# Keeping the residual token by token in a two-layer audio tower: plain fp32 patch embedding, and layer norms by row statistics inside the neighbouring stages

## The chip, the core and the metric

One core of a Trainium2 chip runs the whole program in one launch. The metric is device time in microseconds (us), lower is better. TensorE (PE) multiplies a stationary operand, which a weight load (PEld) brings in, with a moving operand, and writes to PSUM; a matmul of fp32 operands is two records in the trace, each with its own weight load. VectorE (DVE), ScalarE (ACT) and GpSimd (POOL) work beside it, SyncE (SP) issues most DMAs. The engines meet through semaphores.

## The reference

x is 64 batches of 90 channels by 750 samples. 46 patches of 16 samples are embedded to 192 channels, so there are 64 x 46 = 2944 tokens. Two layers follow, each with attention and a mixture of experts, all on a residual h:

```python
h = embed(x)                       # einsum over 90 channels x 16 samples, + bias
h = h + attention0(layernorm(h))   # needs max |layernorm(h)| over all tokens, per channel
h = h + experts0(layernorm(h))     # 4 experts, one chosen per token
h = h + attention1(layernorm(h))
h = h + experts1(layernorm(h))     # 8 experts, two chosen per token, weighted
# layernorm: (h - mean) / sqrt(var + 1e-5) over the 192 channels
```

## The kernel before

The tokens are in G = 8 groups of GT = 368 (8 batches). The residual lies channel by channel in `hT`: two tiles of 96 partitions (channels) by 2944 tokens; `xT` holds the normed tokens in the same way. The stages run one behind the other, each in a block of its own that ends when all its engines are done; inside a block the order on each engine is the order in which its code is written.

- **embed** (L120). PE turns the weights W (L183: the stationary operand is a slice of `tok_w` with a step of 16 elements), ACT and DVE split them into a high and a low part. For each group ACT makes `x_high` (L268) and DVE `x_low` (L241); PE multiplies three pairs of parts (L198: weights stationary, x moving with a step of 16 elements, 96 fp32r matmuls of 368 columns a group). ACT and DVE add the bias into `hT`.
- **layernorm** (L278), four times. PE multiplies `hT` by a matrix of 1/C for the means (L317), DVE subtracts, ACT squares, PE sums the squares (L325), ACT takes roots, DVE inverts and spreads the values on a diagonal, PE copies them to all channels (L330), DVE multiplies into `xT`. Two rounds of four groups.
- **attention0** (L389). It begins with the maximum of `xT` over all tokens (L662), prepares weights, then loops over the groups. Its projection (L592) has the weights stationary; DVE adds the result to `hT` (L771).
- **experts** twice: *route* copies a group of `xT` to `ffn_staged` (L1451), PE makes scores (L1389) and turns the tokens into rows (L1395); in the second layer `hT` is staged and turned too. ACT stores the rows. Then DVE decides (from L1474), POOL scatters the rows to memory with indirect DMAs (L1373). *run_experts* works tile by tile. *gather* fetches the results with indirect DMAs (L1785); for the first layer PE turns them back (L1799) and DVE adds them to `hT` (L1810); for the second, DVE mixes and SP stores (L1819, L1826).
- **clear_semaphores** (L66), once, between the layers: a block of its own in which POOL clears all semaphores used so far.
- **attention1** (L813): 8 groups of mixed heads; the end adds into `hT` (L1120, L1123).

## Time and profile before

| | us |
|---|---|
| runs shown | 2159.18, 2172.93, 2175.07 |
| median | 2172.93 |
| the profiled execution: span from first to last instruction | 2157.5 |
| busy in the span: PE, DVE, ACT, POOL | 1867.8, 990.2, 619.7, 179.1 |

The page gives no time of the profiled execution but its span; the runs lie 1.7 to 17.6 us above it. The stages follow one another, so the span can be cut at the ends of the stages: embed ends at 269.4, the first layer norm at 308.2, attention0 at 653.5, its layer norm and the routing up to the first decision at 724.0; the first gather begins at 939.2 and attention1 at 1020.7; that ends at 1647.8, and the second routing's first decision is at 1726.2. In a row of the trace the tile names stand with the result first; "x12" is a count, and the bracket says how long the engine sat idle and who released it.

### The profile page before, as it was taken

To read this page: it belongs to the slowest core of one execution; us is meant where nothing else is said; L and a number is where in the kernel's file an instruction comes from. 1 tells how busy PE (TensorE), PEld (TensorE's weight loads), DVE (VectorE), ACT (ScalarE), POOL (GpSimd) and SP (SyncE) were. 2 spreads that over 40 slices of the span, in tenths; PEclk is the share of its full clock that TensorE was granted. 3 is DMA by queue.
4 is the path that set the end of the run, shared out by engine and by line. 5 is a ranking of instruction groups with operands and counts; after the bars stand their busy time and mean duration, and the time that the engine had idled before them with its cause. 6 is when DMAs were issued, how large, how long until landed. Compare 5 with 4: busy or idle time off the path is not lost. (4 is left out here: it accounts for less than half of the span.)

```text
span 2157.5 us, 28681 instructions
## 1 busy us (share of the span) xinstructions
PE 1867.8 (87%) x9483; PEld 1281.6 (59%) x9484; DVE 990.2 (46%) x2020; ACT 619.7 (29%) x920; POOL 179.1 (8%) x239
## 2 busy tenths in 40 slices
PE   5999978999998469957899999999997809999991
PEld 4888745666655447735555555555555806777771
DVE  4222064555544212224486778677766332222223
ACT  2222032232222012202165556555652201111110
POOL 1000000000000210040000000000000043000045
PEclk9999976878866579966899999999997558999996
DMA  5322000000001411110000000000000772111123
GB/s 139 79 61 57 0 11 1 0 0 0 0 0 38 125 40 31 33 50 9 0 1 1 0 0 0 0 0 0 0 0 0 182 233 69 32 33 33 33 71 88
DMA packets 70370, 78.15 MB, mean 36 GB/s; under 512 B 6836, under 2 KB 59767, under 8 KB 70330
## 3 DMA queue, kind: packets, MB, share of 16 engines
q1 hardware_dynamic: 63420, 64.10, 11.2%
q0 software_dynamic: 6912, 13.58, 2.1%
q8 instruction: 20, 0.33, 0.1%
q14 instruction: 18, 0.15, 0.0%
HBM read 47.87 MB, written 29.79 MB: 36 GB/s over the span
## 5 line engine op out<-in xcount | busy, mean ns | idle before, releaser
L927 PE MATMUL a_ps_ring<-a_kmix,a_q_masked 102*92 102x368 f32 x768 | 253.7, 475 | 14.5 <-ACT a_kmix L1014 8.1
L1676 PE MATMUL ffn_ps_hid<-ffn_w,ffn_xt 96*128 (+1 forms) x632 | 224.6, 498 | 0.6 <-issue 0.6
L1087 DVE SCALAR_TENSOR_TENSOR a_mid<-a_maps,a_conv_wide,a_mid 92x368 f32<-92x368 f32 x336 | 200.9, 598 | 11.9
L1726 ACT ACTIVATE ffn_hid<-ffn_ps_hid 128x768 f32<-128x768 f32 x79 | 64.1, 811 | 453.9 <-PE ffn_ps_hid L1676 453.9
L927 PEld LDWEIGHTS a_ps_ring<-a_kmix,a_q_masked 102*92 102x92 f32 x768 | 116.8, 159 | 118.4 <-issue 33.0
L1044 ACT ACTIVATE a_maps<-a_ps_ring 92x736 f32<-92x736 f32 x192 | 149.7, 780 | 118.0 <-PE a_ps_ring L927 118.0
L1693 PE MATMUL ffn_ps_y<-ffn_w,ffn_hidT 128*128 x948 | 167.2, 326 | 2.5 <-DVE ffn_hidT L1738 2.5
L902 PE MATMUL a_ps_ring<-xT,a_kmixT 96*96 (+3 forms) x512 | 164.9, 473 | 0.0
L1676 PEld LDWEIGHTS ffn_ps_hid<-ffn_w,ffn_xt 96*128 96x128 f32 (+1 forms) x632 | 116.8, 195 | 68.4 <-issue 7.2
L1693 PEld LDWEIGHTS ffn_ps_y<-ffn_w,ffn_hidT 128*128 128x128 f32 x948 | 152.2, 190 | 3.5 <-issue 3.0
L1734 DVE COPY ffn_xt<-ffn_ps_x_turned 96x256 f32<-96x256 f32 x79 | 33.2, 420 | 212.9 <-PE ffn_ps_x_turned L1664 212.9
L902 PEld LDWEIGHTS a_ps_ring<-xT,a_kmixT 96*96 96x96 f32 (+1 forms) x512 | 81.4, 162 | 71.4 <-ACT a_qT L1008 0.8
L1030 ACT ACTIVATE a_fine<-a_mid,a_conv_wide 92x368 f32<-92x368 f32 x192 | 117.0, 682 | 3.7 <-DVE a_mid L1087 3.7
L1664 PE MATMUL ffn_ps_x_turned<-ident,ffn_x_tile 128*96 128x128 f32 x158 | 31.2, 279 | 90.3 <-DMA ffn_x_tile<-ffn_sorted_x 89.3
L1743 DVE COPY ffn_y<-ffn_ps_y 128x192 f32<-128x192 f32 x79 | 28.3, 358 | 171.5 <-PE ffn_ps_y L1696 171.5
L1738 DVE COPY ffn_hidT<-ffn_ps_hid_turned 128x768 f32<-128x768 f32 x79 | 75.7, 958 | 45.3 <-PE ffn_ps_hid_turned L1684 45.3
L198 PE MATMUL tok_y<-x_low,tok_wT_high 96*96 96x368 f32 x256 | 81.4, 489 | 10.8 <-DVE x_low L241 10.8
L1664 PEld LDWEIGHTS ffn_ps_x_turned<-ident,ffn_x_tile 128*96 128x96 f32 x158 | 19.8, 128 | 117.0 <-issue 105.1
L538 PE MATMUL a_ring<-a_kT,a_q_masked 96*92 96x46 f32 x768 | 82.3, 287 | 7.8 <-DVE hT L771 4.5
L538 PEld LDWEIGHTS a_ring<-a_kT,a_q_masked 96*92 96x92 f32 x768 | 80.0, 192 | 14.5 <-DVE hT L771 7.4
L1103 DVE SCALAR_TENSOR_TENSOR a_amap<-a_fine,a_conv_wide,a_amap 92x368 f32<-92x368 f32 x144 | 86.1, 598 | 5.1
L638 ACT ACTIVATE a_pT<-a_turn 46x276 f32<-46x276 f32 x128 | 49.1, 392 | 119.7 <-PE a_turn L552 119.7
(237 smaller groups left out, 2715.8 us busy)
## 6 DMA issues: line engine op xcount, KB each, us to landing
x_half<-in_x SPq DMA_DIRECT2D x16, 1035.0 KB, 7.9
ffn_x_tile<-ffn_sorted_x SPq DMA_DIRECT2D x79, 96.0 KB, 1.9
ffn_sorted_y<-ffn_y SPq DMA_DIRECT2D x79, 96.0 KB, 1.6
ffn_sorted_x<-zeros SPq DMA_DIRECT2D x1, 5088.0 KB, 18.6
ffn_sorted_y<-zeros SPq DMA_DIRECT2D x1, 5088.0 KB, 21.0
ffn_w<-in_L_ffn_W SPq DMA_DIRECT2D x2, 2304.0 KB
ffn_w<-in_L_ffn_W SPq DMA_DIRECT2D x8, 576.0 KB
ffn_sorted_x<-zeros SPq DMA_DIRECT2D x1, 2496.0 KB, 10.3
```

Of the source, the lines that this page charges most:

```text
L198: mm = pe.matmul(psY[s][k][0:rows, 0:GT], w[:, p, cols], x[:, :, p:N * PATCH:PATCH], start=(n == 0 and p == 0), stop=(n == 2 and p == PATC ...
L538: mm = pe.matmul(ring[s][0:NN, j, N * pr:N * pr + N], qm[:, pr // 3, pr % 3, b, :], kT[:, pr // 3, N * b:N * b + N], start=True, stop=True)
L902: mm = pe.matmul(ring[job % 2][0:CA, j, 0:GT], kmixT[k][0:r, o, CA * m:CA * m + CA], xT[k][0:r, bass.ds(i * GT, GT)], start=(k == 0), stop ...
L927: mm = pe.matmul(ring[job % 2][0:NN, j, 0:O1 * N], qm[:, p // 3, p % 3, b, :], kmix[:, p // 3, b, :, :], start=True, stop=True)
L1030: act.activation(fine[p % 2][:, j, :], mid[p % 2][:, :, :].rearrange("m b n -> m (b n)"), ACT.Relu, bias=const(p, B3 + j), scale=const(p, ...
L1044: act.activation(maps[p % 2][:, 2 * bb:2 * bb + 2, :, :].rearrange("m j o n -> m j (o n)"), ring[job % 2][0:NN, :, 0:O1 * N], ACT.Relu).th ...
L1087: ins = dve.scalar_tensor_tensor(out=mid[p % 2][:, :, :], in0=m[:, :, o, :], scalar=const(p, W2 + o), in1=mid[p % 2][:, :, :], op0=ALU.mul ...
L1103: ins = dve.scalar_tensor_tensor(out=out, in0=f[:, j, :], scalar=const(p, W4 + j), in1=out, op0=ALU.mult, op1=ALU.add)
L1676: mm = pe.matmul(psH[s][:, half, 0:F // 2], xt[s][0:r, k, :], w1[k][0:r, :, :].rearrange("c e f -> c (e f)")[:, bass.ds(e * F + half * (F ...
L1693: pe.matmul(psY[:, s, 0:C], hidT[:, q, :], w2[:, :, :, :].rearrange("p e q c -> p (e q c)")[:, bass.ds(e * (FC * C) + q * C, C)], start=(q ...
L1726: act.activation(hid[s][:, :].rearrange("p (a f) -> p a f", a=2), psH[s][:, :, 0:F // 2], func).then_inc(h_kept[s], 1)
L1738: dve.tensor_copy(hidT[:, :, :].rearrange("f (a q) p -> f a (q p)", a=2), psT[:, :, 0:384]).then_inc(t_kept[s], 1)
```

## The change

The residual is now `h` [128, 24, 192]: 24 tiles of tokens (three a group, of 128, 128 and 112 rows), with the channels along the free dimension. `self.both` holds the normed tokens by channel for the two attentions, as `xT` did.

- embed: no split. x is loaded for a whole group in three slots, a slice of it (90 x 128, step 16) is stationary and the weights (90 x 192 fp32) move: 16 matmuls a tile, 384 in all, unrolled. For each tile DVE adds the bias, takes `bn_stats` and `bn_aggr`, ACT the root, DVE the inverse and the normed rows, PE turns them (two transposes), ACT stores them in `both`. DVE takes each group's maximum there, so attention0 only reduces 8 values.
- The four layer norm blocks are gone: norm 1 is in embed, norms 2 and 4 are in route (which turns the normed rows for the scores and needs no turning of x or h back to rows), norm 3 is in `gather_norm`, which also starts the loads of attention1's weights on SP.
- attention0's projection has the tokens stationary and the weights moving. attention1 writes its output to `mixed` by channel; the second route turns it and adds it to `h`.
- The semaphores are cleared by POOL inside route.

The core of the diff:

```diff
+    def norm_stats(self, dve, j, src, stat, mv, stat_made, mv_made):
+
+        r = ROWS[j % Q3]
+        dve.bn_stats(stat[0:r, j % 4, :], src).then_inc(stat_made, 1)
+
+        def second():
+            dve.wait_ge(stat_made, j + 1)
+            dve.bn_aggr(mv[0:r, j, :], stat[0:r, j % 4, :]).then_inc(mv_made, 1)
+
+        return second
...
-                        parts = ((wT_high, low[s]), (wT_low, high[s]), (wT_high, high[s]))
...
+                    if j >= YB:
+                        pe.wait_ge(y_kept, j - YB + 1)
+                    for p in range(PATCH):
+                        at = 128 * PATCH * q + p
+                        mm = pe.matmul(psY[j % YB][0:r, 0:C], xs[s][0:CH, at:at + PATCH * (r - 1) + 1:PATCH], wT[0:CH, p, :],
+                                       start=(p == 0), stop=(p == PATCH - 1))
+                    mm.then_inc(y_done, 1)
...
+                for j in range(RT + LAG):
+                    if j < RT:
+                        tile(j)
+                    if j >= LAG:
+                        turn(j - LAG)
...
-                        for k in range(2):
-                            r = CA + k
-                            mm = pe.matmul(ring[s][0:CA, 0, 0:GT], wT[k][0:r, 3, CA * m:CA * m + CA], oT[0:r, k, :],
-                                           start=(k == 0), stop=(k == 1))
+                        for q in ((0, 1), (2,))[m]:
+                            for k in range(2):
+                                r = CA + k
+                                mm = pe.matmul(ring[s][0:ROWS[q], q % 2, 0:C], oT[0:r, k, 128 * q:128 * q + ROWS[q]], wT[k][0:r, 3, :],
+                                               start=(k == 0), stop=(k == 1))
...
-                for k in range(2):
-                    dve.tensor_reduce(gmax[:, k:k + 1], xT[k][0:CA, :], AX.X, ALU.max, apply_absolute_value=True)\
-                       .then_inc(maxed, 1)
+                dve.tensor_reduce(gmax[:, :], self.gmax[:, :, :], AX.X, ALU.max).then_inc(maxed, 2)
...
+                self.clear_semaphores(pool)
                 pool.wait_ge(cleared, 16)
...
+                for j in range(RT + LAG):
+                    if last and j < RT:
+                        turn_mixed(j)
+                    if 2 <= j < RT + 2:
+                        turn(j - 2)
+                    if j >= LAG:
+                        scores(j - LAG)
...
+                for j in range(RT + 1):
+                    r = ROWS[j % Q3]
+                    if last and j < RT:
+                        dve.wait_ge(mixed_turned, j + 1)
+                        dve.tensor_tensor(h[0:r, j, :], h[0:r, j, :], psM[j % 2][0:r, 0:C], ALU.add).then_inc(h_made, 1)
+                    if j >= 1:
+                        invert(j - 1)
+                    if j < RT:
+                        if last:
+                            dve.wait_ge(h_made, j + 1)
+                        aggregate = self.norm_stats(dve, j, h[0:r, j, :], stat, mv, stat_made, mv_made)
+                    if j >= 1:
+                        normalise(j - 1)
+                    if j < RT:
+                        aggregate()
...
-        t.layernorm("norm2")
-        t.experts("ffn0", ["L0_ffn_gate_w", "L0_ffn_gate_b", "L0_ffn_gate_center", "L0_ffn_w1", "L0_ffn_b1", "L0_ffn_w2",
-                           "L0_ffn_b2"], TILES0, last=False)
-        t.clear_semaphores()
```

In the code, a tile's loop on ACT is: root of tile j, then the copy of tile j-2 out of PSUM; `gather_norm` has the same loop on DVE as route, with an add of the gathered rows to `h` at its head.

On PE, in embed, the loop over pairs of groups was (x_low, x_high: parts of x; tok_wT: turned weights):

```order
L198 MATMUL tok_y<-x_low,tok_wT_high 96x368 x32
L198 MATMUL tok_y<-x_high,tok_wT_low 96x368 x32
L198 MATMUL tok_y<-x_high,tok_wT_high 96x368 x32
L188 REGISTER_ALU
L188 COMPARE_AND_BRANCH
```

and is now, from the third tile on (x_group: a slot of x; tok_xn: normed rows):

```order
L204 MATMUL tok_y<-tok_wT,x_group 112x192 x16
L204 MATMUL tok_y<-tok_wT,x_group 128x192 x16
L214 MATMUL tok_psT<-ident,tok_xn 96x128 x2
L204 MATMUL tok_y<-tok_wT,x_group 128x192 x16
L214 MATMUL tok_psT<-ident,tok_xn 96x128 x2
```

Sixteen matmuls of 192 columns and the two transposes of the tile three before alternate; nothing is split.

On DVE, in the second route, the loop before staged two groups of tokens and kept scores:

```order
L1457 COPY ffn_score<-ffn_ps_scores 128x16
L1458 ISA
L1458 COPY ffn_score<-ffn_ps_scores 112x8
L1451 ISA
L1451 COPY ffn_staged_0<-xT 96x368
L1451 REGISTER_ALU
L1451 COPY ffn_staged_0<-xT 96x368
L1451 REGISTER_ALU
L1451 COPY ffn_staged_1<-hT 96x368
L1451 REGISTER_ALU
L1451 COPY ffn_staged_1<-hT 96x368
```

and one tile of the loop now is:

```order
L1392 TENSOR_TENSOR h<-h,ffn_ps_mixed 128x192
L1374 RECIPROCAL ffn_inv<-ffn_dev 128x1
L125 BN_STATS ffn_stat<-h 128x6
L1379 TENSOR_SCALAR ffn_x_rows<-h,ffn_mv,ffn_inv 128x192
L129 BN_AGGR ffn_mv<-ffn_stat 128x2
```

The staging copies are gone; the residual add and the norm, which stood in stages ahead of it, are in the loop, five instructions a tile.

On POOL, between the first gather and attention1, there stood:

```order
L1785 DMA ffn_got<-ffn_sorted_y,ffn_pos 112x192
L1764 UNCONDITIONAL_BRANCH
L69 UNCONDITIONAL_BRANCH
L72 ISA x124
L68 UNCONDITIONAL_BRANCH
L362 UNCONDITIONAL_BRANCH
L365 MEMSET norm_diag 32x368 x4
```

and the clears (L72) now stand in the first route, ahead of the scatter:

```order
L1261 IOTA ffn_e_int 128x4
L1262 IOTA ffn_t_int 128x26
L1263 MEMSET ffn_score 128x96
L1267 MEMSET ffn_norm_xt 1x128 x3
L72 ISA x54
L1276 DMA ffn_sorted_x<-ffn_x_rows,ffn_pos 3328x192 x24
```

with 58 more at the same place of the second route: what was a block of its own now runs while DVE norms the tiles.

## Rows read from the trace of the kernel before

**Rows 1.** Busy time by stage: start:end, length, PE, PEld, DVE, ACT, POOL, clock, DMA, GB/s.

```profile
28.80:269.40 240.60, 239.95 (x768) 195.26 (x768) 49.86 (x22) 40.40 (x22) 0.00 (x0) 1.00 0.26 60
269.40:308.20 38.80, 36.40 (x176) 24.55 (x176) 21.07 (x49) 13.34 (x21) 1.45 (x5) 0.78 0.00 0
308.20:326.10 17.90, 3.03 (x16) 2.39 (x17) 15.31 (x24) 3.15 (x5) 3.62 (x9) 0.54 0.14 33
326.10:653.50 327.40, 310.22 (x2368) 201.40 (x2368) 167.50 (x344) 87.42 (x184) 6.95 (x16) 0.79 0.00 0
653.50:724.00 70.50, 63.90 (x320) 51.39 (x320) 28.45 (x83) 18.52 (x35) 2.53 (x9) 0.60 0.39 104
939.20:1020.70 81.50, 50.40 (x224) 30.93 (x224) 31.87 (x96) 13.31 (x20) 24.24 (x29) 0.58 0.13 34
1020.70:1647.80 627.10, 592.11 (x2833) 350.87 (x2833) 444.79 (x900) 330.73 (x480) 9.83 (x19) 0.97 0.00 0
1647.80:1726.20 78.40, 71.60 (x368) 58.85 (x368) 32.77 (x99) 19.36 (x47) 2.64 (x9) 0.61 0.49 126
```

**Rows 2.** Timeline of PE at the start: start, length, engine, line, result<-operands, count, [idle].

```profile
8.19 1.49 PE L183 MATMUL tok_psT<-ident,tok_w 96*90 96x96 f32 x8 [8.19 <-DMA tok_w<-in_L_tok_W]
...
28.82 1.52 PE L198 MATMUL tok_y<-x_low,tok_wT_high 96*96 96x368 f32 x4 [10.76 <-DVE x_low L241]
```

**Rows 3.** The page's DMA issues: count, size of one, us from issue to landing.

```profile
x_half<-in_x SPq DMA_DIRECT2D x16, 1035.0 KB, 7.9
```

**Rows 4.** The page's costliest groups, embed's first third: busy us, mean ns | idle.

```profile
L198 PE MATMUL tok_y<-x_low,tok_wT_high 96*96 96x368 f32 x256 | 81.4, 489 | 10.8 <-DVE x_low L241 10.8
```

**Rows 5.** Timeline of PE in the second layer's experts, three pieces that follow each other.

```profile
2086.81 0.38 PE L1664 MATMUL ffn_ps_x_turned<-ident,ffn_x_tile 128*96 128x128 f32 x2
2087.03 2.11 PE L1693 MATMUL ffn_ps_y<-ffn_w,ffn_hidT 128*128 x12
2089.08 0.59 PE L1696 MATMUL ffn_ps_y<-ffn_b,ones 1*128 x2
```

**Rows 6.** Groups by line, weight loads of a strided and of a contiguous operand.

```profile
L183 PEld LDWEIGHTS tok_psT<-ident,tok_w 96*90 96x90 f32 x32 | 4.6, 185 | 12.8 <-POOL row_valid L114 7.8 <-DVE tok_wT_low L231 4.8
...
L386 PEld LDWEIGHTS a_turn<-ident,a_w_nat 96*96 96x96 f32 x16 | 2.4, 193 | 8.0 <-DMA a_w_nat<-in_L_attn_proj_weight 6.8 <-DVE a_wT L667 1.2
```

**Rows 7.** Timeline of DVE and ACT in the second route's decisions.

```profile
1727.75 0.36 DVE L1478 TENSOR_TENSOR ffn_pick<-ffn_code,ffn_e_code 128x192 f32<-128x192 f32 x1
...
1731.54 0.22 ACT L1420 ACTIVATE ffn_weight<-ffn_best 128x24 f32<-128x24 f32 x1 [3.62 <-DVEq L1488]
1731.79 0.18 DVE L1490 TENSOR_SCALAR ffn_best<-ffn_weight 128x24 f32<-128x24 f32 x1 [0.35 <-ACT ffn_weight L1420]
```

**Rows 8.** Groups by line: small matmuls of both routes, and a DVE operation with column scalars.

```profile
L1389 PE MATMUL ffn_ps_scores<-ffn_gate,ffn_staged 96*128 96x4 f32 (+3 forms) x192 | 40.4, 342 | 10.7 <-DVE ffn_staged L1451 10.7
...
L712 DVE TENSOR_SCALAR a_q_masked<-a_qT,head_mask 96x368 f32<-96x368 f32 x96 | 31.5, 402 | 1.2 <-DVE a_kT L705 0.8
```

**Rows 9.** Timeline of the first gather (first and last group) and of the second gather's start.

```profile
944.31 1.84 PE L1799 MATMUL ffn_back<-ident,ffn_got 128*96 128x128 f32 x6 [8.36 <-DMA ffn_got<-ffn_sorted_y,ffn_pos]
...
970.59 1.84 PE L1799 MATMUL ffn_back<-ident,ffn_got 128*96 128x128 f32 x6 [1.80 <-DMA ffn_got<-ffn_sorted_y,ffn_pos]
...
2114.97 7.99 DVE L1819 SCALAR_TENSOR_TENSOR ffn_x_rows<-ffn_x_rows,ffn_weight,ffn_h_rows 128x192 f32<-128x192 f32 x24 [2.11 <-PEq L1566]
...
2117.84 5.94 POOL L1785 DMA_INDIRECT ffn_got<-ffn_sorted_y,ffn_pos  x1 [0.30 <-issue]
```

**Rows 10.** Timeline of DVE in attention0: the residual add of three groups in a row.

```profile
428.48 0.97 DVE L771 TENSOR_TENSOR hT<-hT,a_ring 96x368 f32 x2
...
462.15 0.97 DVE L771 TENSOR_TENSOR hT<-hT,a_ring 96x368 f32 x2
...
505.38 0.98 DVE L771 TENSOR_TENSOR hT<-hT,a_ring 96x368 f32 x2
```

**Rows 11.** Timeline of DVE at the start of attention0: the maximum over all tokens.

```profile
308.21 6.34 DVE L662 TENSOR_REDUCE a_gmax<-xT 96x1 f32<-96x2944 f32 x2 [0.32 <-PEq L285]
```

More of the change, by code:

```diff
@@ L202, in over_groups @@
[L202 to L214 removed]
+                for i in range(2):
+                    pe.wait_ge(wT_made[i], PATCH // 4)
@@ L246, in keep @@
-                def keep(i, s):
-                    dve.wait_ge(y_done[s], i + 2)
-                    dve.tensor_scalar(hT[1][0:CB, bass.ds((i * 2 + s) * GT, GT)], psY[s][1][0:CB, 0:GT],
-                                      bias[0:CB, 1:2], None, ALU.add).then_inc(y_kept_dve[s], 1)
-                over_groups(dve, split, keep)
+                for k in range(1, PATCH // 2, 2):
+                    dve.wait_ge(turned, k + 1)
+                    dve.tensor_copy(four(k), psT[1][0:CH, 0:384]).then_inc(wT_made[1], 1)
@@ new lines, in _, with keep @@
+                    act.activation(four(k), psT[0][0:CH, 0:384], ACT.Copy).then_inc(wT_made[0], 1)
+                act.wait_ge(const_made, CONSTANTS)
+                def keep(j):
+                    g, q = j // Q3, j % Q3
+                    at, r = GT * g + 128 * q, ROWS[q]
+                    act.wait_ge(x_turned, j + 1)
+                    act.activation(self.both[0:CA, :, at:at + r], psT[j % 2][0:CA, 0:256].rearrange("c (k p) -> c k p", k=2)[:, :, 0:r],
+                                   ACT.Copy).then_inc(x_kept, 1)
@@ L383, in turn_blocks @@
+                for j in range(RT + 2):
+                    if j < RT:
+                        r = ROWS[j % Q3]
+                        act.wait_ge(mv_made, j + 1)
+                        act.activation(dev[0:r, j:j + 1], mv[0:r, j, 1:2], ACT.Sqrt, bias=self.eps[0:r, 0:1]).then_inc(rooted, 1)
+                    if j >= 2:
+                        keep(j - 2)
     def turn_blocks(self, pe, bank, src, cols):
@@ L1315, in route @@
             psS = [ps(f"scores{s}", [128, 512]) for s in range(2)]
-            psR = [ps(f"rows{u}", [128, 2, 512]) for u in range(2)]
+            psT = [ps(f"turned{u}", [128, 512]) for u in range(2)]
+            psM = [ps(f"mixed{u}", [128, 512]) for u in range(2)] if last else None
             psP, psC = ps("before", [128, 512]), ps("counts", [128, 512])
@@ new lines, in scores @@
+                def scores(j):
+                    g, q = j // Q3, j % Q3
+                    pe.wait_ge(x_kept, j + 1)
+                    if q == 0 and g >= 2:
+                        pe.wait_ge(score_kept, g - 1)
+                    for k in range(2):
+                        mm = pe.matmul(psS[g % 2][0:ROWS[q], E * q:E * q + E], xt[j % 3][0:CA + k, k, 0:ROWS[q]], gw[k][0:CA + k, :],
+                                       start=(k == 0), stop=(k == 1))
+                    mm.then_inc(scored, 1)
@@ new lines, in _ @@
+            @block.sync
+            def _(sp):
+                load_next(sp)
+            @block.tensor
+            def _(pe):
+                for j in range(RT):
+                    r = ROWS[j % Q3]
+                    pe.wait_ge(normed, j + 1)
+                    if j >= 2:
+                        pe.wait_ge(x_kept, j - 1)
+                    for k in range(2):
+                        mm = pe.transpose(psT[j % 2][0:CA, 128 * k:128 * k + r], xn[j % 2][0:r, CA * k:CA * k + CA], self.ident[0:r, 0:r])
+                    mm.then_inc(x_turned, 1)
@@ new lines, in _, with invert, normalise @@
+            @block.vector
+            def _(dve):
+                def invert(j):
+                    r = ROWS[j % Q3]
+                    dve.wait_ge(rooted, j + 1)
+                    dve.reciprocal(inv[0:r, j:j + 1], dev[0:r, j:j + 1]).then_inc(inverted, 1)
+                def normalise(j):
+                    r = ROWS[j % Q3]
+                    dve.wait_ge(inverted, j + 1)
+                    if j >= 2:
+                        dve.wait_ge(x_turned, j - 1)
+                    dve.tensor_scalar(xn[j % 2][0:r, :], h[0:r, j, :], mv[0:r, j, 0:1], inv[0:r, j:j + 1], ALU.subtract, ALU.mult)\
+                       .then_inc(normed, 1)
+                for j in range(RT + 1):
+                    r = ROWS[j % Q3]
+                    if j < RT:
```

589 lines of the change are left out of this document (245 added, 344 removed).

## The prediction

> **What bounds the kernel now.** I first read the table of busy time by stage [rows 1]. The reader is to see there that PE is busy for nearly the whole of each stage that the change touches: 239.95 of 240.60 us of embed's products, 36.40 of the 38.80 us of the first layer norm, 63.90 of the 70.50 us of the second norm with its routing, 71.60 of the 78.40 us of the fourth with its. The two attentions and the expert stages are PE's too. So a stage gets shorter where PE gets less to do or where the stage is folded into another, and the table's lengths are what there is to win: 308.2 us up to the end of the first norm, 70.5, 81.5 and 78.4 us at the other three places, 539 us in all. Then I read the rows that price what replaces them [rows 2 to 9], and the loop of attention0, whose pace varies [rows 10].
>
> **Embed with the first norm.** Removed are the splits, 768 fp32r matmuls of 368 columns, and the norm block. One such matmul takes 81.4 / 256 = 0.318 us [rows 4]. Added are 384 plain fp32 matmuls (24 tiles by 16), each two records, so again 768 records, but of 192 columns with 128 stationary ones. The experts run this very shape, at the full clock: twelve records begin at 2087.03 and the next piece at 2089.08 [rows 5], 2.05 / 12 = 0.171 us each. Bounds: 0.166 us if fp32 went by columns as in embed now (0.318 x 192 / 368), and 0.318 us if a narrower matmul saved nothing. I take 0.171, the same shape: 768 x 0.171 = 131.3 us. The two transposes of a tile cost 2087.03 - 2086.81 = 0.22 us [rows 5]; 21 pairs lie between products: 4.6 us.
>
> What differs from the experts' rows is that x is read as the stationary operand with a step of 16 elements. That is in the trace: the weights are turned from slices with the same step, 4.6 us for 32 loads of 90 columns, 0.144 us each, and contiguous slices of 96 columns take 2.4 / 16 = 0.150 us [rows 6]. So the step costs nothing here, and a load of 0.15 us fits beside a product of 0.17.
>
> The start: W lands at 8.19 as now [rows 2]. Eight sets of four transposes follow, 1.49 us a pair of sets [rows 2]; ACT and DVE each copy one set of a pair, about 0.56 us (estimate: 0.36 us for 192 columns and 0.18 for 24 [rows 7] make 1.07 ns a column, so 384 take 0.57). Four times 2.05 us: products begin at 16.4 instead of 28.82, since no x need be split. The first half of x, queued behind W, is there by 8.2 + 7.9 = 16.1 [rows 3]. Later halves come two a group, 15.8 us, under 3 x (32 x 0.171 + 0.22) = 17.1 us of products; if that cover were gone, embed would go at the loads' 126 us plus their start, not much longer. A tile's row statistics (1.5 us of DVE, below, and under 1 us of ACT) lie beside 5.7 us of products. After the last product one tile's chain is left: add, statistics, root, inverse, normed rows, transposes, copy, a group's maximum, some ten steps of about half a microsecond: 5 us, and 1 us for the block's end. Sum: 16.4 + 131.3 + 4.6 + 6 = 158.3 us where 308.2 stood: **-149.9**.
>
> **One tile of the new loops.** On DVE: inverse and bn_aggr are tiny (0.18 us [rows 7] plus about 0.03 between operations: 0.21 each). bn_stats is not in the trace; its input is 128 x 192, for which a tensor operation takes 0.36 [rows 7]. Bounds: 0.2 (192 columns at 1.07 ns without any start) and 0.72 (two passes); I take 0.39 with the gap, since it reads one tensor once. The normed rows use column scalars; 368 columns of that take 31.5 / 96 = 0.33 [rows 8], I take 0.28 for 192. The root on ACT costs DVE a round trip, 0.35 us idle in the like case [rows 7]. Without an add at its head (route of layer 0): 0.35 + 0.42 + 0.39 + 0.28 = 1.44 us. With the add (0.39, during which the root comes): 1.48 us.
>
> **Norm 2 in the first route.** 5.4 us before the first tile, as now (PE idles 10.7 us over both routes until the first staged tokens [rows 8]), 24 x 1.44 = 34.6, and 3.5 us for the last tile's way through PE, ACT and the scores: 43.5 for 70.5 us: **-27.0**. PE has four small matmuls and two transposes a tile, 6 x 40.4 / 192 = 1.26 us at the clock that these routes have now [rows 8], just below DVE's pace.
>
> **Gather, clears and norm 3.** The first group is there at 944.31, 5.1 us after the start; the last at 970.59, so POOL issues a tile in 26.28 / 21 = 1.25 us [rows 9]. DVE with 1.48 is slower: 5.1 + 35.5 + 3.5 + 1 = 45.1 for 81.5 us [rows 1]: **-36.4**. The clears (124 on POOL) go to two places where POOL waits for the decisions anyway, behind 35 us of tiles; without that cover they would cost a few us each. SP's loads for attention1 start earlier and are done long before it.
>
> A cost stands against this. While DVE ran 24 operations on two SBUF tensors without a break, POOL's indirect DMA took 5.94 us and ended only after them [rows 9], and the new loop has such an add per tile. The Trainium skill ("SBUF — State Buffer", section "SBUF: two separate sides") says that GpSimd cannot write descriptors while DVE holds the port that they share; the trace agrees, with this 5.94 us. If each POOL issue waited for the add and the normed rows of a tile, it would take 1.25 + 0.39 + 0.28 = 1.92 us, and the stage 24 x 0.44 = 10.6 us more. I take nothing for it, as DVE has breaks here, and keep it in the first rival.
>
> **Norm 4 in the second route.** PE has two more transposes, 8 x 0.21 = 1.68 us a tile, and the loop now goes round: normed rows, turn, scores, turn of the next `mixed` tile, add. At that clock I take 1.8 us: 5.4 + 43.2 + 3.5 = 52.1 for 78.4 us: **-26.3**. Bounds 1.48 (DVE) and 2.2.
>
> **Attention0.** The maximum (6.34 us of DVE [rows 11]) goes, but the weights are loaded and turned meanwhile; I take nothing, at best -6. The projection has 12 records of 192 columns for 8 of 368: 2.05 for 2.54 us, eight times: **-4**. attention1 swaps one DVE operation for another of the same shape: nothing.
>
> **Sum.** -149.9 - 27.0 - 36.4 - 26.3 - 4 = -243.6 us on the span of 2157.5: 1913.9. The runs lie 1.7 to 17.6 us above that span; with the middle, 9 us, the forecast is 1923 us, about 250 us below the median of 2172.93.
>
> **Rivals.**
> - *The tile loops go by latency*, 2.2 us a tile in all three (a slower bn_stats, waits between DVE, ACT and PE, POOL held up): + 18.2 + 17.3 + 9.6 = 45 us, 1968. For it: bn_stats is unseen. Chance 0.15.
> - *Attention0's pace shifts.* Its adds are 33.7 and then 43.2 us apart [rows 10] for the same work, at a mean granted clock of 0.79 [rows 1], between the 1.2 and 2.4 GHz levels. Seven loops all at the one or the other, against the mean of 38.45: -33 or +33 us, 1890 or 1956. The change shortens each loop a little, which may change where the clock falls. 0.08 each.
> - *The step of 16 costs the weight load twice the time*, 0.29 us, and the loads become embed's bound: 768 x (0.288 - 0.171) = 90 us, 2013. Against it: [rows 6], where the step shows nothing. 0.04. The Trainium skill ("SBUF — State Buffer", section "Door 1: The DMA port swizzle") speaks for this one: an access that crosses to a new 16-byte line pays a penalty, and here each element does; it gives no price.
> - *Slower than before:* a strided load that also does not hide behind the product before it. From a price of 0.171 + 243.6 / 768 = 0.49 us for load and product the whole gain is gone; at 0.55 the time is 2214. Against it: PE and PEld overlap in embed now, 239.95 and 195.26 us busy in 240.60 [rows 1]. 0.01.
>
> That leaves 0.64 for the forecast, whose own range is 1898 to 1952. The range 1888 to 1968 takes in the first two rivals. A measurement of this kernel can tell about 1% from no change; the cases give 0.97 for faster by more, 0.01 within 1% (a load and product of 0.46 to 0.52), 0.02 slower.
>
> **What would show it.** Right: embed's products at about 0.17 us a record from 16 us on, PE at the full clock there, attention0 beginning near 158; 43, 45 and 52 us at the other three places; POOL's gather at 1.25 us a tile. Wrong: records of 0.29 us or more in embed with PEld as busy as PE; gaps on DVE in the tile loops before the inverse or the add; POOL issues of 1.9 us; attention0's groups all at one of its two paces.

## The result, and the profile after

The changed kernel takes **2025.34 us** (median of four runs, 2023.31 to 2026.14) against 2172.98 for the kernel before, measured beside it: ratio 0.932, 95% interval 0.929 to 0.935. That is 148 us faster. The forecast was 1923, with a range of 1888 to 1968, so it was wrong: 100 us of the expected gain are missing. The profiled execution has a span of 2023.3 us where the sum gave 1913.9, and the difference of 109.4 us is what has to be found.

Busy time by stage in the changed kernel, in the columns of [rows 1]:

```profile
15.00:271.60 256.60, 255.93 (x814) 249.71 (x814) 32.16 (x127) 16.73 (x48) 0.00 (x0) 1.00 0.25 59
...
274.10:291.20 17.10, 3.03 (x16) 2.33 (x17) 9.32 (x23) 3.15 (x5) 3.63 (x9) 1.00 0.13 35
291.20:637.30 346.10, 329.28 (x2400) 227.01 (x2400) 166.52 (x344) 87.49 (x184) 6.96 (x16) 0.73 0.00 0
637.30:671.50 34.20, 28.40 (x144) 25.68 (x144) 20.91 (x116) 14.81 (x49) 0.86 (x6) 0.54 0.80 215
...
886.80:924.50 37.70, 15.44 (x48) 5.69 (x48) 26.79 (x120) 13.98 (x49) 23.74 (x24) 0.50 0.25 72
...
1549.90:1596.30 46.40, 39.43 (x192) 33.62 (x192) 30.99 (x146) 14.79 (x49) 0.96 (x6) 0.50 0.99 264
```

| stage, us | before | forecast | after | after minus forecast |
|---|---|---|---|---|
| up to the end of embed and norm 1 | 308.2 | 158.3 | 274.1 | +115.8 |
| attention0 with its preamble | 345.3 | 341.3 | 363.2 | +21.9 |
| norm 2 and route 0, to the first decision | 70.5 | 43.5 | 34.2 | -9.3 |
| gather 0 and norm 3 | 81.5 | 45.1 | 37.7 | -7.4 |
| attention1 | 627.1 | 627.1 | 625.4 | -1.7 |
| norm 4 and route 1 | 78.4 | 52.1 | 46.4 | -5.7 |
| the rest (decisions, experts, last gather) | 646.5 | 646.5 | 642.3 | -4.2 |

So embed lost 116 us against the forecast, attention0 lost 22, and the three tile loops gave 22 more than expected. Embed's records and the experts' of the same shape, from the table of lines with shapes kept apart (busy us, mean ns of one):

```profile
L204 PE MATMUL tok_y<-tok_wT,x_group 90*128 90x192 f32 x512 | 167.2, 527 | 0.7 <-issue 0.7
L204 PEld LDWEIGHTS tok_y<-tok_wT,x_group 90*128 90x128 f32 x512 | 162.5, 335 | 1.1 <-ACT tok_wT L273 1.0
...
L1628 PE MATMUL ffn_ps_y<-ffn_w,ffn_hidT 128*128 x948 | 168.6, 328 | 2.5 <-DVE ffn_hidT L1673 2.5
...
L1628 PEld LDWEIGHTS ffn_ps_y<-ffn_w,ffn_hidT 128*128 128x128 f32 x948 | 153.3, 191 | 3.5 <-issue 3.0
```

A record costs 167.2 / 512 = 0.327 us in embed (with the turns taken out 0.320), 0.178 in the experts; a load 0.335 against 0.191. PEld is as busy as PE (249.71 of 255.93 us). That is what my third rival promised, the step of 16 that doubles the load, and its time, 2013, is near. The experiments show that it was nevertheless the wrong cause.

### The profile page after: what moved, and what is told of

It is laid out like the page before. It is cut to its first block and busy times, and to the rows that moved or that the text cites. A ratio compares the mean times of both kernels' runs of the same rounds, so it can differ in the third digit from the quotient of the medians.

```text
span 2023.3 us, 26658 instructions
## 1 busy us (share of the span) xinstructions
PE 1762.0 (87%) x8859; PEld 1260.2 (62%) x8860; DVE 912.6 (45%) x2163; ACT 567.1 (28%) x963; POOL 174.1 (9%) x224
## 5 line engine op out<-in xcount | busy, mean ns | idle before, releaser
L204 PE MATMUL tok_y<-tok_wT,x_group 90*128 90x192 f32 (+1 forms) x768 | 250.4, 527 | 0.7 <-issue 0.7
L204 PEld LDWEIGHTS tok_y<-tok_wT,x_group 90*128 90x128 f32 (+1 forms) x768 | 241.0, 327 | 3.8 <-ACT tok_wT L273 1.0
L254 DVE TENSOR_TENSOR h<-tok_y,tok_bias 128x192 f32<-128x192 f32 (+1 forms) x24 | 8.6, 358 | 224.1 <-PE tok_y L204 224.1
L447 PE MATMUL a_ring<-a_kT,a_q_masked 96*92 96x46 f32 x768 | 93.3, 309 | 9.5 <-DVE h L680 6.2
L447 PEld LDWEIGHTS a_ring<-a_kT,a_q_masked 96*92 96x92 f32 x768 | 91.0, 214 | 14.2 <-issue 7.4
```

What stands on the lines that cost most here:

```text
L204: mm = pe.matmul(psY[j % YB][0:r, 0:C], xs[s][0:CH, at:at + PATCH * (r - 1) + 1:PATCH], wT[0:CH, p, :], start=(p == 0), stop=(p == PATCH - 1))
L447: mm = pe.matmul(ring[s][0:NN, j, N * pr:N * pr + N], qm[:, pr // 3, pr % 3, b, :], kT[:, pr // 3, N * b:N * b + N], start=True, stop=True)
```

## Experiments

| run | time, us | attention0 loop, us | what it is |
|---|---|---|---|
| changed kernel | 2025.3 | 345.7 | |
| e1_contig | 2031.8 | 350.7 | contiguous slices, which hold other tokens |
| e2_steps | 2087.5 | 351.9 | ladder of steps, and added probes |
| e3_add_early | 2000.7 | 308.3 | attention0's adds earlier |
| e4_flat | 2028.8 | 345.0 | x copied so that slices are contiguous |
| e5_bursts | 2051.7 | 344.9 | bursts and pauses in embed |
| e6_warm | 1948.9 | 345.6 | one burst ahead of embed's products |
| e7_pad96 | 1958.6 | 346.0 | 96 rows, six of zeros |
| e8_bursts2 | 2146.1 | 355.6 | five kinds of burst, each after a pause |
| e9_flat_warm | 1912.0 | 351.9 | e4 and e6 together |
| e10_best | 1876.5 | 310.4 | e4, e7's rows and e3 together |
| e11_before_warm | 2171.3 | 326.8 | the kernel before with a burst |
| e12_warm_steps | 1936.4 | 337.9 | e2's ladder behind e6's burst |

The loop is counted in the profiled execution, from its first projection record to the start of its last add (326.8 in the kernel before). With the changed kernel's order of attention0 it lies between 337.9 and 355.6. The times of e3, e4, e6 and e9 are medians of four runs, that of e10 of six; the other experiments have a single run.

### Is it the step? e1_contig, e2_steps, e4_flat

```
- xs[s][0:CH, at:at + PATCH * (r - 1) + 1:PATCH]   # at = 128 * PATCH * q + p
+ xs[s][0:CH, at:at + r]                           # e1: at = 128 * PATCH * q + r * p
+ xs[s][0:CH, at:at + step * (r - 1) + 1:step]     # e2: step = (1, 2, 3, 4, 6, 8, 12, 16)[g]
+ flat[g % 2][0:CH, p, 128 * q:128 * q + r]        # e4: flat copied from xs by ACT and DVE, "c (t p) -> c p t"
```

> The changed kernel, but the stationary slices of embed's products are contiguous runs of the x tile instead of every 16th element (so the wrong tokens meet the right weights; the same number of matmuls of the same shape). In the changed kernel a record of embed takes 0.33 us and embed's products end at 269. Theory 1, the step of 16 makes the weight load the bound: a load of 128 columns falls from 0.333 to about 0.19 us, records to 0.171 us, the products end near 15 + 131 + 5 = 151, and the time falls by 118 us, from 2025 to about 1907. Theory 2, something else holds the records at 0.33 (plain fp32 against 16 changing moving slices, the copies beside it, PSUM): no change, 2025. Attention0 then starts 118 us earlier with nothing in it changed: if its slower loop (346 us, 327 before) comes from its own edit, it stays within 5 us; if it comes from where it stands in the run, it moves.

> The changed kernel, but the step of the stationary slices differs by group: 1, 2, 3, 4, 6, 8, 12, 16 elements for groups 0 to 7 (the wrong tokens in all but the last), and behind embed's last product six added sets of 16 matmuls whose result nobody reads, with a contiguous stationary slice of 96 columns and the x tile as the moving operand: 128 columns at steps 1, 2, 4, 8, 16, and 368 columns at step 16. A group takes 31.8 us at step 16 now. Theory 1a, each element outside the line of 16 bytes of the one before costs: step 1 17 us, step 2 about 22 to 24, step 3 about 28, and steps 4 to 16 all 31.8. Theory 1b, the price grows with the distance: steps 2 to 4 near 17 to 20, 8 about 24, 16 31.8. Theory 1c, a bank or alignment of 64 bytes: 16 alone dear, 3, 6 and 12 near 17. The moving sets: if a moving operand pays for the step as a stationary one does (2.6 ns a column), 128 columns take 0.11 to 0.12 us a record at step 1 and 0.33 at 16; if only the weight load pays, all five sets of 128 columns are alike and the set of 368 takes 0.32 us a record.

> The changed kernel with one more step in embed: ACT copies each group's first half of x, DVE its second, into a tile in which the tokens of one patch element lie side by side, and PE loads its stationary slices from there, contiguous. Added: 16 copies of 90 x 2944 (about 1.7 to 3.2 us each), beside 16 us of products per group; at the start the first copy lies on the path, 2 to 3 us. Theory 1 (the step makes the load the bound): products at 0.171 us a record, embed ends near 272 - 118 + 3 = 157, time 2025 - 115 = 1910, which is about what was forecast for the change itself. Theory 2 (something else holds the records): time 2025 or a few us more. A rival to the gain: copies that read with a step of 16 take 6 us or more each and become the bound, 8 x 12 us on two engines still under the products, but the norm's chain behind them late: 1915 to 1930.

Measured: e1's embed has the same pace, 320 records in 100 us, and takes 2031.8 us; e4 gains nothing, 2028.8. In e2 the steps make no difference at all. PE's timeline (start, length, engine, line, operands, count; the three tiles are of steps 2, 12 and 16, the last two rows are probes with 128 moving columns at steps 1 and 16):

```profile
56.05 10.45 PE L205 MATMUL tok_y<-tok_wT,x_group 90*128 90x192 f32 x32
...
226.64 10.44 PE L205 MATMUL tok_y<-tok_wT,x_group 90*112 90x192 f32 x32
...
237.25 10.47 PE L205 MATMUL tok_y<-tok_wT,x_group 90*128 90x192 f32 x32
...
272.26 7.14 PE L226 MATMUL tok_psT<-x_group,tok_wT 90*96 90x128 f32 x32 [0.44 <-ACT xT L295]
...
300.77 7.15 PE L234 MATMUL tok_psT<-x_group,tok_wT 90*96 90x128 f32 x32
```

A tile takes 10.24 us from its start to the turn behind it, at every step and whether 128 or 112 columns are loaded. A load that bounds would show the 112. It is the moving columns that are slow: 0.320 us for 192, 7.0 / 32 = 0.219 for 128, that is 1.7 ns a column. Theory 1 of all three runs fell. (The probes with moving steps of 4 and 8 took 7.29 and 7.45 us from start to start, against 6.94 at step 1 and 6.97 at 16: a step in the moving operand cost up to 7% here.) The same stretch of the changed kernel shows what else is slow (PE's timeline, a turn and a tile):

```profile
56.09 0.63 PE L214 MATMUL tok_psT<-ident,tok_xn 128*96 128x128 f32 x2
56.51 10.44 PE L204 MATMUL tok_y<-tok_wT,x_group 90*128 90x192 f32 x32
```

Two transposes take 56.51 - 56.09 = 0.42 us; in the experts two of the same shape take 0.22 [rows 5]. Everything on PE in embed runs at half the rate. The granted clock has two levels, 1.2 and 2.4 GHz, and the pace is that of the lower, while the column of the clock says 1.00 from the first instruction on.

### What brings the clock up? e5_bursts

Added in embed: pauses of PE (it waits for three clears by POOL) and bursts such as

```
+ for n in range(16):
+     pe.matmul(psB[0:96, 0:368], w_nat[0:96, 0, 96 * (n % 8):96 * (n % 8) + 96],
+               w_nat[0:96, 1, 8 * n:8 * n + 368], start=True, stop=True)
```

> The changed kernel with bursts of other matmuls among embed's products, whose results nobody reads, and two pauses of PE. What the first four runs left open: embed's records take 0.320 us at any step of the slices and for 112 or 128 loaded columns; its pairs of transposes take 0.43 us there and 0.22 in the experts, so embed runs at half the rate, though the column of granted clock says 1.00 from the start; the pace doubles some microseconds into attention0. The bursts: A, ahead of W's turning, 16 fp32 matmuls (32 records) with 96 rows and 96 columns loaded and 368 moving; tiles 0 to 7; a pause of PE of 10 us or more, made by POOL; tiles 8 to 11; burst B, as A, without a pause; tiles 12 to 15; a second pause and burst C, as A; tiles 16 to 19; burst D, 16 matmuls of 128 rows and 128 columns loaded and 384 moving; tiles 20 to 23. At the low rate a record of 368 takes 0.62 us, at the high 0.31; embed's own records 0.32 and 0.16 to 0.17. Theory K (90 busy rows are too few for the high clock): bursts B and C, perhaps only D, turn fast within microseconds, and the tiles behind stay fast or fall back. Theory S (the start of a program holds the low clock until PE has paused for long): burst A stays slow all through, tiles 8 to 11 turn fast behind the first pause. Theory E (only what comes after embed's block brings the clock up): all bursts and tiles slow. If A turns fast and the tiles behind stay fast, embed ends far earlier.

PE's timeline (L190 is burst A, L197 W's turning, L231 burst B, L213 the tiles; in brackets the idle time ahead):

```profile
8.07 13.41 PE L190 MATMUL burst<-tok_w 96*96 96x368 f32 x32 [8.07 <-DMA tok_w<-in_L_tok_W]
...
21.32 0.82 PE L197 MATMUL tok_psT<-ident,tok_w 96*90 96x96 f32 x8
...
26.47 40.52 PE L213 MATMUL tok_y<-tok_wT,x_group 90*128 90x192 f32 x128 [0.69 <-ACT tok_wT L294]
...
120.45 10.59 PE L213 MATMUL tok_y<-tok_wT,x_group 90*112 90x192 f32 x32 [10.39 <-POOL scratch L182]
...
163.18 12.63 PE L231 MATMUL burst<-tok_w 96*96 96x368 f32 x32
175.64 7.15 PE L213 MATMUL tok_y<-tok_wT,x_group 90*128 90x192 f32 x32
...
182.85 7.26 PE L213 MATMUL tok_y<-tok_wT,x_group 90*128 90x192 f32 x32
```

Burst A turned fast (32 records at the low rate would be 19.9 us, they took 13.4), so the start of a program does not hold the clock: theory S fell. Behind A came W's turning, and the tiles fell back. From then on the column shows what the pace shows: 0.50 from 29 us to 168, at the same 10.24 us a tile for which the changed kernel's column said 1.00. One stretch of it (columns as in [rows 1]):

```profile
40.00:44.00 4.00, 4.00 (x14) 4.00 (x13) 0.00 (x0) 0.00 (x0) 0.00 (x0) 0.50 0.00 0
```

The pause did nothing. Burst B, in the middle of gapless products, turned fast, and the products behind it stayed fast: 7.0 us a tile of 128 columns instead of 10.24.

### Which property counts? e8_bursts2, e7_pad96

> The changed kernel with a pause of PE of some 10 us ahead of tiles 4, 8, 12, 16 and 20, each followed by a burst of 32 fp32 records or more whose results nobody reads, each at first at the low rate. Ahead of tile 4: 90 rows, 96 columns loaded, 368 moving. Of 8: 96 rows, six of them zero, the same columns. Of 12: 96 rows, 368 moving at a step of 7 elements. Of 16: embed's own shape but 96 rows: 128 columns loaded, 192 moving (64 records). Of 20: embed's own shape with 90 rows and contiguous operands. Records of 368 take 0.62 us at the low and 0.31 at the high rate, of 192 columns 0.32 and about 0.17. Theory R (the number of rows decides): the bursts ahead of 4 and 20 stay slow to their end, those ahead of 12 and 16 turn fast; the one ahead of 8 tells whether zero rows count. Theory L (loads of 128 columns for 192 moving ones are too little work): those ahead of 16 and 20 stay slow and 4 turns fast. Theory V (the step of the operands decides): the one ahead of 12 stays slow, 4, 8, 16 and 20 turn fast. Tiles behind a fast burst stay fast.

PE's timeline, the five bursts and one tile behind the second:

```profile
66.93 19.94 PE L230 MATMUL tok_burst<-tok_w 90*96 90x368 f32 x32 [10.39 <-POOL scratch L183]
...
139.90 13.33 PE L234 MATMUL tok_burst<-pad 96*96 96x368 f32 x32 [10.39 <-POOL scratch L183]
153.06 6.34 PE L212 MATMUL tok_y<-tok_wT,x_group 90*112 90x192 f32 x32
...
191.34 21.28 PE L238 MATMUL tok_burst<-tok_w 96*96 96x368 f32 x32 [10.62 <-POOL scratch L183]
...
265.64 14.11 PE L241 MATMUL tok_burst<-tok_w 96*128 96x192 f32 x64 [10.39 <-POOL scratch L183]
...
318.71 20.85 PE L244 MATMUL tok_burst<-tok_w 90*128 90x192 f32 x64 [10.59 <-POOL scratch L183]
```

90 rows stay slow in both shapes (19.94 / 32 = 0.62 us a record of 368 columns, 20.85 / 64 = 0.326 of 192). 96 rows turn fast in both shapes, and six rows of zeros count as rows. 96 rows whose moving operand has a step of 7 stay slow (21.28). So two of the three theories hold a part: the number of rows that the instruction names, and a step in the moving operand. Two things stay open. Only 90 and 96 rows were set against each other, so nothing says what a number between them or below 90 would do. And the records with the step of 7 were also slower at the low rate, 0.66 us against 0.62, so whether the step itself or that pace kept the clock down isn't shown.

> The changed kernel with embed's products over 96 rows instead of 90, rows 90 to 95 of x and of W zero (DVE clears them ahead of the loads); the same number of matmuls, steps and columns. Theory 1, what counts for the clock is the rows that an instruction names: the products raise the clock themselves within some microseconds of their start, embed ends near 195, time 2025 - 75 = 1950. Theory 2, zero rows or something else than the rows (the columns loaded, the step, the operands' values) decide: no rise, embed as long as now plus the 3 to 6 us by which x comes later: 2028 to 2031. The kernel before had 96 rows with six of zeros in embed, in fp32r, and stayed at the low rate there too, which speaks for theory 2.

```
- xs[s][0:CH, at:at + PATCH * (r - 1) + 1:PATCH], wT[0:CH, p, :]
+ xs[s][0:96, at:at + PATCH * (r - 1) + 1:PATCH], wT[0:96, p, :]    # rows 90 to 95 cleared by DVE
```

PE's timeline, the first four tiles:

```profile
30.77 29.21 PE L209 MATMUL tok_y<-tok_wT,x_group 96*128 96x192 f32 x128 [0.69 <-issue]
```

Measured: 1958.6 us. The first four tiles take 29.2 us together (41.3 in the changed kernel), the others 7.1 and 6.2 each: theory 1, by six rows of zeros alone, although clearing them held W's turning back to 22.8 us.

### The clock alone, then the step again: e6_warm, e9_flat_warm, e12_warm_steps

e6 has a burst of 12 matmuls between W's turning and the first product; e9 has it and e4's copies; e12 has it and e2's ladder.

> The changed kernel with 12 added fp32 matmuls (24 records, 96 rows and 96 columns loaded, 368 moving, results unread) between W's turning and embed's first product. In the run with bursts such a burst brought the clock up in about 5 us, and the products right behind bursts B and C stayed at the high rate (7.1 us a tile of 128 columns, 6.25 of 112, with 0.2 for the turn), while those behind burst A, with W's turning between, fell back. Theory 1, embed's products can hold the high clock but not raise it: the burst costs about 10 us and the records go from 0.320 to 0.213 us, 768 x 0.107 = 82 us less, so embed ends near 199 instead of 271 and the time is 2025 - 72 = 1953, with some 20 us to either side from attention0's clock. Theory 2, the products fall back within some microseconds as behind burst A: 2025 + 9 = 2034.

> The changed kernel with both the burst of 12 matmuls ahead of embed's first product and the copies of x that make the stationary slices contiguous. Theory 1, at the high clock the step of 16 does cost the weight load (0.313 us a load of 128 columns behind bursts B and C, 0.191 in the experts) and the load is what bounds the record: 0.213 falls to 0.171 us, 768 x 0.042 = 32 us less than with the burst alone, embed ends near 170, time 1953 - 32 = 1921. Theory 2, the step costs nothing there either, and 0.213 is held by something else: as the burst alone, 1953 to 1956.

Measured: e6 1948.9 us, ratio to before 0.901 (0.898 to 0.905), with embed's products at the high rate from 25 to 192 us; e9 1912.0 us, 0.884 (0.880 to 0.888). Both as their first theories said, within 4 and 9 us. The stretch of embed's products in e6 (columns as in [rows 1]):

```profile
25.20:192.00 166.80, 166.80 (x804) 166.10 (x803) 30.43 (x119) 15.51 (x44) 0.00 (x0) 1.00 0.33 78
```

From the tables of lines, e6 and then e9:

```profile
L208 PE MATMUL tok_y<-tok_wT,x_group 90*128 90x192 f32 x512 | 116.1, 385 | 0.0
L208 PEld LDWEIGHTS tok_y<-tok_wT,x_group 90*128 90x128 f32 x512 | 114.2, 313 | 0.2
```

```profile
L220 PE MATMUL tok_y<-tok_wT,x_flat 90*128 90x192 f32 x512 | 85.8, 326 | 0.0
L220 PEld LDWEIGHTS tok_y<-tok_wT,x_flat 90*128 90x128 f32 x512 | 83.0, 190 | 0.3
```

At the high rate the load with the step takes 0.313 us instead of 0.190 and is the bound: with the step PE's busy time is 116.1 + 51.2 us over embed's 768 records, without it 85.8 + 42.9, 39 us less. At the low rate the same step cost nothing, since the product beside it took 0.320 anyway.

> The run with the burst ahead of embed's products, but the step of the stationary slices differs by group, 1, 2, 3, 4, 6, 8, 12 and 16 elements for groups 0 to 7 (the wrong tokens in all but the last): the ladder of the second run again, now at the high clock, where it could not show before. Known at the high clock: 0.163 us a record of 128 or 112 loaded columns at step 1, and 0.222 us (128 columns) or 0.195 (112) at step 16, 7.1 us against 5.2 a tile. Theory of lines: an element that lies in another line of 16 bytes than the one before it costs, wherever it lies: step 1 5.2 us a tile, steps 4 to 16 all 7.1, steps 2 and 3 between or hidden behind the products at 5.2. Theory of distance: the price grows with the step, 4 at about 5.6, 8 at about 6.1. Theory of the 64-byte stride: 16 alone at 7.1, steps 3, 6 and 12 at 5.2. Time near 1940.

PE's timeline, one tile of 128 columns each of steps 2, 3, 4, 6, 8, 12 and 16:

```profile
46.23 5.37 PE L209 MATMUL tok_y<-tok_wT,x_group 90*128 90x192 f32 x32
...
57.05 5.83 PE L209 MATMUL tok_y<-tok_wT,x_group 90*128 90x192 f32 x32
...
74.25 7.70 PE L209 MATMUL tok_y<-tok_wT,x_group 90*128 90x192 f32 x32
...
96.56 7.37 PE L209 MATMUL tok_y<-tok_wT,x_group 90*128 90x192 f32 x32
...
117.92 7.90 PE L209 MATMUL tok_y<-tok_wT,x_group 90*128 90x192 f32 x32
...
140.77 8.81 PE L209 MATMUL tok_y<-tok_wT,x_group 90*128 90x192 f32 x32
...
166.27 7.29 PE L209 MATMUL tok_y<-tok_wT,x_group 90*128 90x192 f32 x32
```

Steps 1 and 2 are alike (the first four tiles, three of step 1 and one of 2, take 5.2 us each), 3 costs a little, and the jump lies between 3 and 4 elements, that is between 12 and 16 bytes. Above it 8 and 12 are somewhat dearer than 4, 6 and 16, in no order of distance. The theory of lines fits best, though it doesn't say why step 12 takes 8.81 us and step 16 only 7.29.

### The kernel before: e11_before_warm

> The kernel before with one addition: a burst of 24 fp32 matmuls (48 records, 96 rows and columns, 368 moving, results unread) between W's turning and embed's first product. Its embed ran 768 fp32r records of 368 columns, moving at a step of 16, at 0.313 us each; a step of 7 in the moving operand kept a burst of 96 rows from raising the clock. If embed of before stood at the low rate too, and its products hold the high rate once it is there, records fall to about 0.16 to 0.25 us, the stage loses 50 to 120 us less 15 for the burst, and the time goes from 2171 to 2065 to 2135. If products whose moving operand has a step cannot hold the clock either, the time is 2171 + 15 = 2186, and if 0.313 was the high rate for fp32r, the same 2186 with the clock's column at 1.00 throughout embed.

Measured: 2171.3 us in one run, where the kernel before took 2159.8 beside it: nothing is won. Busy time by stretch of this run (columns as in [rows 1]):

```profile
40.00:100.00 60.00, 59.17 (x190) 48.08 (x191) 14.06 (x6) 10.97 (x5) 0.00 (x0) 0.51 0.44 101
100.00:200.00 100.00, 100.00 (x322) 81.44 (x322) 27.50 (x12) 22.63 (x12) 0.00 (x0) 0.50 0.29 67
```

This is embed at 322 records in 100 us, the pace of the kernel before (0.313 us each), now with 0.50 in the clock's column. The kernel before ran its embed at the low rate too, and the 1.00 of [rows 1] there is what the column shows ahead of its first change. Whether products with a step in the moving operand could hold the high rate stays open: PE waited 3.9 us for x between the burst and the products, and the clock fell there.

### Attention0: e3_add_early, and all together: e10_best

```
  shift(i + 1, 0); shift(i + 1, 1)
- normalise(i + 1, 0)
  for m in range(2):
+     if more and m == 1: normalise(i + 1, 0)
...
- pe.wait_ge(p_made[0], i * 2 + 1)               # PE: ahead of all of scores(i, 2)
+ scores(i, 2, (p_made[0], i * 2 + 1))           # PE: ahead of its last matmul only
```

> The changed kernel, with attention0's order at a group's end altered: DVE adds the first projection before it normalises the next group's first scores, and PE waits for those normalised scores at the last matmul of the next scores instead of at the first. In the changed kernel PE idles 0.3 and then 1.2 us there (0.4 and 0.6 in the kernel before), and the granted clock falls from 1.00 to 0.50 at every group's end (before: at two of three). Theory 1, those idle stretches bring the clock down: with about 0.3 us left the clock stays up through more groups' ends, the loop goes from 346 to 327 or less (at best, at the pace of 33.7 us a group, near 290), and the time from 2025 to 2006 or less. Theory 2, the projection's own form (12 records of 192 columns with 128 columns loaded each) or the clock's own course makes the loop longer: within 4 us of 346, time 2021 to 2026.

PE's timeline at one group's end, in the kernel before, in the changed kernel and then in e3:

```profile
389.85 2.34 PE L538 MATMUL a_ring<-a_kT,a_q_masked 96*92 96x46 f32 x24 [0.62 <-DVE hT L771]
```

```profile
390.18 1.55 PE L502 MATMUL a_ring<-a_wT,a_oT 96*128 96x192 f32 x8
392.03 0.91 PE L502 MATMUL a_ring<-a_wT,a_oT 96*112 96x192 f32 x4 [0.30 <-DVE a_shifted L634]
394.15 3.85 PE L447 MATMUL a_ring<-a_kT,a_q_masked 96*92 96x46 f32 x24 [1.22 <-DVE h L680]
```

```profile
385.82 1.14 PE L503 MATMUL a_ring<-a_wT,a_oT 97*128 97x192 f32 x6
387.26 0.91 PE L503 MATMUL a_ring<-a_wT,a_oT 96*112 96x192 f32 x4 [0.29 <-DVE a_shifted L635]
388.00 2.10 PE L449 MATMUL a_ring<-a_kT,a_q_masked 96*92 96x46 f32 x24
```

In the changed kernel the second projection has four short records, so PE reaches its wait for DVE's add earlier than before and stands idle 1.22 us (0.62 in the kernel before). The same 24 records then take 3.85 us: the clock has fallen, as it does at every group's end there. In e3 the wait is gone, they take 2.10, and three groups in a row follow at 32.3, 32.3 and 34.2 us instead of 39 to 49. The loop takes 308.3 us in the profile, 37 less than in the changed kernel and 19 less than before the change, as theory 1 said. Two groups of that loop still take 44.7 and 42.5 us: the clock falls at some ends even so. The runs took 1990, 1991, 2011 and 2011 us, at a mean granted clock of 0.89 in the faster two and 0.88 in the others; the profile is of one of the faster two, and the 2011 lie outside theory 1's "2006 or less". The two halves of the edit, DVE's order and PE's wait, weren't run apart.

> All three corrections at once: x made contiguous for the stationary slices by copies on ACT and DVE; embed's products over 96 rows, six of them zero (cleared by DVE and POOL beside the loads), which in earlier runs brought the clock up without a burst; and attention0's first add ahead of the next normalising, which shortens PE's idle stretches at a group's end. Theory (the three causes are separate and add up): against the run with burst and copies (1912) the burst's 10 us go and some 3 to 5 us of products at the low rate come, and the loop of attention0 goes from about 346 to 311 to 332 us: 1912 - 6 - 24 = 1882, between 1870 and 1900. Rival 1: the zeros delay W's turning or the first copy, and the start loses what the burst cost: 1888. Rival 2: attention0's clock depends on where in the run the loop starts more than on its idle stretches, and the early add brings nothing here: 1906.

Measured: **1876.5 us** (1873.9 to 1881.7), ratio 0.867 (0.864 to 0.871): 283 us faster than the kernel before and 149 faster than the changed one. Its loop takes 310.4 us. The sum holds within 6 us, but not term by term, and that is luck. The first product waits 5.0 us for ACT's copy, as in e4 (4.9), and starts at 20.4 us, so that attention0's loop begins at 174.5 instead of e9's 176.0: 1.5 us won where 6 were expected. The loop is 41.5 us shorter than in e9's profile, where 24 were expected.

## Why the prediction was wrong, point by point

- **What bounds each stage** was right in the main: PE in embed and attention0, DVE in the first route, PE in the second (DVE waits 9.4 us there for PE's turn of `mixed`, and a tile takes 1.61 us where I had 1.8). It was wrong in the gather, where I had DVE at 1.48 us a tile slower than POOL: DVE waits there seven times for the rows that POOL fetches, and the pace is POOL's.
- **Embed's start** was right: products from 15.0 us (16.4 forecast), and nothing waits for x.
- **The price of a record, 0.171 us, is the step that failed.** It was taken from the experts "at the full clock", since the column of [rows 1] says 1.00 for embed. The record took 0.320. I called the experts' records "this very shape", but [rows 5] has them over 128 rows and embed's go over 90, and the rows made the difference: over 96 rows, six of them zeros, embed's own products raised the clock (e7). Two causes were hidden in the price. The clock: with a burst ahead, the records' busy time goes from 167.2 + 83.6 us (the two shapes in the changed kernel) to 116.1 + 51.2, 84 us. The step: 39 us more once it is gone. Together they are 122 us, and with both corrected a record takes 5.2 / 32 = 0.163 us, just below the forecast.
- **"So the step costs nothing here" was wrong in its reading.** The strided load of 90 columns was compared with a contiguous one of 96 [rows 6], and the latter stands in a stage whose clock is 0.54 [rows 1]. Had embed stood at the high rate, equal times would have meant that the step costs something; in fact embed stood at the low rate as well. [rows 2] told it: eight transposes in 1.49 us, 0.186 each, against 0.11 in [rows 5]. Behind burst A, with the clock up and the same step, eight of them take 0.82 us. Two rows that were quoted side by side contradicted the clock's column, and I believed the column.
- **The rival of the doubled load** gave 2013 and its signature, PEld as busy as PE, appeared. A run with contiguous slices was needed to see that at this clock the step cost nothing. A rival's time that comes true does not show its mechanism.
- The Trainium skill ("SBUF — State Buffer", section "Door 1: The DMA port swizzle") speaks of a penalty when an access crosses to a new 16-byte line. With the clock up the trace agrees: the jump lies between steps of 12 and 16 bytes, 5.83 and 7.70 us a tile.
- The Trainium skill ("TensorE: Matmul & The Clock Gate", section "What's actually happening") says that the array is throttled by default and that activity releases it. Here 250 us of products over 90 rows without a gap did not, and the same products over 96 rows did; the measurement decides.
- **Attention0** was costed by its records alone (-4), and lost 19 us in the loop. With the new form of the projection a wait went from 0.62 to 1.22 us and the clock fell at every group's end; without that wait (e3) the loop gained 37. That the form alone did it is argued: no run put the old projection back. The rival "attention0's pace shifts" held the mechanism, but its bound was the pace of one group in [rows 10], 43.2 us, and one group now took 49.3.
- **The tile loops** were right in kind and too dear in size: 34.2, 37.7 and 46.4 us for 43.5, 45.1 and 52.1. DVE's timeline in the first route:

```profile
641.48 0.16 DVE L1374 RECIPROCAL ffn_inv<-ffn_dev 128x1 f32<-128x1 f32 x1 [0.36 <-ACT ffn_dev L1339]
641.56 0.34 DVE L125 BATCH_NORM_STATS2 ffn_stat<-h 128x6 f32<-128x192 f32 x1
641.82 0.36 DVE L1379 TENSOR_SCALAR ffn_x_rows<-h,ffn_mv,ffn_inv 128x192 f32<-128x192 f32 x1
642.10 0.18 DVE L129 BATCH_NORM_AGGREGATE ffn_mv<-ffn_stat 128x2 f32<-128x6 f32 x1
642.64 0.16 DVE L1374 RECIPROCAL ffn_inv<-ffn_dev 128x1 f32<-128x1 f32 x1 [0.36 <-ACT ffn_dev L1339]
```

  A tile takes 642.64 - 641.48 = 1.16 us where I had 1.44. The normed rows took 0.36 instead of 0.28 and the round trip to ACT is 0.36 as taken, but an operation starts about 0.08 us before the row ahead of it ends, where I had added 0.03 after each. The statistics, unseen before, take 0.34 us for 192 columns, within the bounds.
- **POOL's issues beside DVE**: 24 gathers from 886.81 to 916.63, 1.30 us apart (1.25 forecast), not 1.92. The fear of the shared port did not come true in a loop in which DVE has breaks.
- **attention1 and the rest** were right within 5 us.

## What to carry to other kernels

Read the clock from durations, not from its column alone: compare a known operation (two transposes, a load) with the same one elsewhere, above all ahead of the column's first change, and never set two rows side by side from stages of unlike clock. A price measured while another limit is slower shows only that the two overlap, so measure again once that limit is lifted: the step cost nothing at the low rate and 39 us at the high. When an edit shortens PE's last work before a wait, look at the idle stretch that it leaves, since half the rate for the next microseconds costs more than the work saved.

## What the runs showed of the hardware

- Gapless fp32 products over 90 rows never raised the granted clock in 250 us; the same shape over 96 rows did (14.11 against 20.85 us for 64 records), and in another shape 96 rows with six of zeros did as well. Once up, products over 90 rows kept it for 167 us (with two transposes over 128 or 112 rows behind each tile from the fourth on).
- One burst over 96 rows with a step of 7 in the moving operand did not raise it in 21 us; nor did the fp32r products with a step of 16 in the 240 us of the kernel before's embed.
- In these traces the column of granted clock shows 1.00 from the start up to its first change, whatever the rate is: embed's 0.320 us a record stands beside 1.00 in the changed kernel and beside 0.50 behind burst A.
- A load of 128 fp32 columns takes 0.190 us contiguous and 0.313 at a step of 16 elements at the high clock; steps of 1 and 2 elements are alike and hidden behind a product of 192 columns. At the low clock a step in the moving operand cost little: 0.217 us a record of 128 columns at steps 1 and 16, 0.228 at 4, 0.233 at 8.
- One strided copy of 90 x 2944 fp32 took 5.18 us on ACT and 2.64 on DVE.
